# A recommendation tower on one core: another order for the first loads, look-ups and table splits

## The edit

In the loads, the dense input of the first half is sent after the third table instead of after the ninth, and the ids of look-ups 5, 6 and 7 are sent between tables 5 to 8. On TensorE the first half's steps change: no batch is turned after the third look-up, and two are left for behind the fifth. On ScalarE a look-up's result is copied before the next table is rounded, at one table after each of the look-ups 0, 1, 2, then 5 and 6, then 7, and table 8 after tile 0's last round of products. On VectorE a look-up's masks are written before a table is lowered. The rounding and lowering of the weights move from behind look-up 5 to behind look-up 6. Nothing of the arithmetic changes.

```diff
-UPPER_AT = {(0, 0): [2], (1, 0): [3], (1, 1): [4], (2, 0): [5], (3, 0): [6], (3, 1): [7], (4, 1): [8]}
-LOWER_AT = {(0, 0): [1], (1, 0): [2], (1, 1): [3], (2, 1): [4], (3, 0): [5], (4, 0): [6, 7, 8]}
+UPPER_AT = {0: [2], 1: [3], 2: [4], 3: [5, 6], 4: [7]}
+LOWER_AT = {(0, 0): [1], (1, 0): [2], (2, 0): [3], (3, 0): [4], (3, 1): [5, 6], (4, 1): [7, 8]}
@@ def first_steps():
+    turns = iter(range(len(FIRST_BATCHES)))
     for n in range(FIRST):
         yield "L", n, 0
-        if n == FIRST - 1:
-            yield "T", 0, n
         yield "L", n, 1
-        yield "T", 0, n + n // (FIRST - 1)
+        if n != 2:
+            yield "T", 0, next(turns)
+    for b in turns:
+        yield "T", 0, b
@@ sync
             load_idx(sp, 0)
-            for i in range(NL):
-                if i < IDS:
-                    load_ids(sp, i)
-                elif i < FIRST:
+            for i in range(IDS):
+                load_ids(sp, i)
+                load_table(i)
+            load_dense(sp, 0)
+            load_idx(sp, 1)
+            for i in range(IDS, FIRST):
+                next_ids(sp, i)
+                load_table(i)
+            for i in range(FIRST, NL):
+                load_table(i)
+                if i < FIRST + IDS:
                     next_ids(sp, i)
-                elif i == FIRST + 2:
-                    next_ids(sp, FIRST)
-                load_table(i)
-                if i == IDS:
-                    load_idx(sp, 1)
             load_idx(sp, 2)
-            for v in range(FIRST + 1, FIRST + IDS):
-                next_ids(sp, v)
-            load_dense(sp, 0)
@@ scalar
                     if i == 1:
                         take_lookup(n)
-                        if n == FIRST:
+                        for j in UPPER_AT.get(n, []):
+                            upper_table(j)
+                        if n == FIRST + 1:
                             upper_weights()
-                    for j in UPPER_AT.get((n, i), []):
-                        upper_table(j)
                 elif kind == "G":
                     take_round(n, i)
+                    if n == 0 and i == ROUNDS - 1:
+                        upper_table(NL - 1)
@@ vector
-                    lowered = LOWER_AT.get((n, i), [])
-                    if i == 0:
-                        for j in lowered:
-                            lower_table(j)
                     if n + 1 < len(LOOKS):
                         mask(n + 1, i)
-                    if i == 1:
-                        for j in lowered:
-                            lower_table(j)
-                    if n == FIRST and i == 1:
+                    for j in LOWER_AT.get((n, i), []):
+                        lower_table(j)
+                    if n == FIRST + 1 and i == 1:
                         lower_weights()
```

## What the kernel has to compute

```python
# 26 tables: 9 of them with 1000 or 1250 rows are looked up on TensorE in this kernel
e = jnp.stack([tbl_0[ids[:, 0]], ..., tbl_25[ids[:, 25]]], axis=1)      # 2048 x 26 x 128
combined = jnp.concatenate([e, r_dense_x[:, None, :]], axis=1)          # 2048 x 27 x 128
interact = jnp.einsum('bfd,bgd->bfg', combined, combined)
z = interact[:, TRIU_I, TRIU_J]                                         # 351 pairs
h = jnp.concatenate([z, r_dense_x], axis=1)                             # 2048 x 479
h = jnp.maximum(h @ W_top1 + b_top1, 0.0)                               # 512
h = jnp.maximum(h @ W_top2 + b_top2, 0.0)                               # 256
y = h @ W_top3
```

## The kernel as it stood

| | |
|---|---|
| median of 3 runs | 432.01 us (431.56 to 434.28) |
| profiled execution, its time / its span | 427.99 us / 426.2 us |
| TensorE busy | 360.5 us, 85% of the span |
| VectorE, ScalarE, GpSimd busy | 216.5, 191.4, 284.6 us |
| mean granted clock of TensorE | 0.956 |
| gathers on GpSimd | 286, 280.2 us busy, 102.1 us idle before them, 79.4 of it issue |

### Profiler output for the unedited kernel

The page is one execution under the profiler, slowest core; times in us unless marked ns, Lnnn a source line. Parts: engine busy times, 40 slices in busy tenths (PEclk is TensorE's granted clock), DMA queues, the critical chain, the costliest instruction groups (busy, mean ns, idle before and its releaser), DMA issues.

```text
span 426.2 us, 8387 instructions
## 1 busy us (share of the span) xinstructions
PE 360.5 (85%) x3058; PEld 344.0 (81%) x3058; DVE 216.5 (51%) x649; ACT 191.4 (45%) x425; POOL 284.6 (67%) x299
## 2 busy tenths in 40 slices
PE   0663567979999999989999999899799999898446
PEld 0653567979999998979998999889798999797345
DVE  4575257773567365635667356616565547311011
ACT  2344252445444544455544544454444553465313
POOL 6777775777777767777677767776767767770200
PEclk9887598999999999999999999999999999999959
DMA  7878543343444445344444435334444433331100
GB/s 169 191 220 215 164 96 84 95 114 96 100 110 104 104 103 92 100 119 106 87 98 113 106 89 117 102 87 102 94 100 107 113 85 96 93 84 40 39 12 0
DMA packets 36010, 44.21 MB, mean 104 GB/s; under 512 B 18678, under 2 KB 28367, under 8 KB 35970
## 3 DMA queue, kind: packets, MB, share of 16 engines
q0 software_dynamic: 9440, 19.01, 21.2%
q1 hardware_dynamic: 26375, 24.63, 21.1%
q10 hardware_dynamic: 155, 0.05, 0.1%
HBM read 38.10 MB, written 5.55 MB: 102 GB/s over the span
## 4 chain that ended last, share of the span: by engine, by line
PE 52%; DMA 15%; SPq 14%; ACT 7%; issue 5%; DVE 3%; POOL 3%; ACTq 1%; POOLq 0%; DVEq 0%
PE look_ps L499 21%; PE gram_ps L515 20%; SPq L364 9%; DMA products<-gram 5%; DMA ids_b<-in_ids_t 5%; SPq L343 4%; PE turn_ps L483 3%; POOL rows L465 3%; DMA dense_x<-in_dense_t 2%; PE shared_ps L523 2%; DVE masks L725 2%; PE shared_ps L525 2%; PE shared_ps L524 2%; DMA rows<-in_tbl,idx 2%; DMA pairs<-products 2%
## 5 line engine op out<-in xcount | busy, mean ns | idle before, releaser
L465 POOL DMA_INDIRECT rows<-in_tbl,idx x286 | 280.2, 980 | 102.1 <-issue 79.4
L725 DVE TENSOR_SCALAR masks<-ids_b,row_no 125x256 fp32r<-125x256 int32 x570 | 175.0, 373 | 80.8 <-PE look_ps L499 58.0
L499 PE MATMUL look_ps<-masks,table_hi 125*128 125x256 f32 x570 | 154.5, 304 | 24.6 <-DVE masks L725 9.9
L499 PE MATMUL look_ps<-masks,table_lo 125*128 125x256 f32 x570 | 145.7, 288 | 0.0
L499 PEld LDWEIGHTS look_ps<-masks,table_hi 125*128 125x128 f32 x570 | 112.1, 197 | 29.8 <-issue 21.8
L499 PEld LDWEIGHTS look_ps<-masks,table_lo 125*128 125x128 f32 x570 | 112.4, 197 | 0.0
L515 PE MATMUL gram_ps<-xt 128*104 128x104 f32 x1024 | 102.4, 258 | 9.3 <-ACT xt L612 9.3
L515 PEld LDWEIGHTS gram_ps<-xt 128*104 128x104 f32 x1024 | 99.4, 174 | 13.1 <-ACT xt L612 13.1
L634 ACT COPY gram<-gram_ps 104x832 f32<-104x832 f32 x64 | 54.6, 853 | 69.5 <-PE gram_ps L515 65.9
L483 PE MATMUL turn_ps<-ident,rows 128*128 128x128 f32 x286 | 46.3, 279 | 16.8 <-ACT xt L612 10.4
L612 ACT COPY xt<-turn_ps 128x512 f32<-128x512 f32 (+2 forms) x82 | 43.8, 535 | 36.2 <-PE turn_ps L483 35.3
(11 more groups left out here) (37 smaller groups left out, 186.5 us busy)
## 6 DMA issues: line engine op xcount, KB each, us to landing
ids_b<-in_ids_t SPq DMA_DIRECT2D x65, 125.0 KB
products<-gram SPq DMA_DIRECT2D x62, 84.5 KB
rows<-in_tbl,idx POOLq DMA_INDIRECT x286
xt<-in_tbl SPq DMA_DIRECT2D x4, 560.0 KB
stage<-in_tbl SPq DMA_DIRECT2D x3, 448.0 KB
dense_x<-in_dense_t SPq DMA_DIRECT2D x8, 128.0 KB
gram<-in_tbl SPq DMA_DIRECT2D x2, 448.0 KB
stage<-in_w1z SPq DMA_DIRECT2D x1, 768.0 KB, 6.2
```

The lines of the kernel that those rows point to most:

```text
L465: pool.indirect_dma_start(rows[:, m % RING, k, :], None, tables[f], bass.IndirectOffsetOnAxis(ap=idx[:, t, f:f + 1], axis=0),).then_inc(s_ ...
L499: last = nc.tensor.matmul(look_ps[:, 0:HS], (table_hi, table_lo)[part][:, table_at[f] + e * PART[f] + k, :], masks[:, e, k, :], start=firs ...
L725: last = nc.vector.tensor_scalar(masks[:, e, k, :], ids_b[:, v % IDS, :], row_no[:, row_kind[LOOKED[f]], at:at + 1], None, ALU.is_equal)
```

## Timing with the edit

The kernel now needs 1.6% less time.

| | before | changed |
|---|---|---|
| median of 12 runs | 432.51 us | 426.53 us |
| ratio to before | | 0.9842 (95% interval 0.9801 to 0.9883) |
| profiled execution, its time / its span | 427.99 / 426.2 us | 424.94 / 423.1 us |
| mean granted clock in it | 0.956 | 0.967 |
| TensorE busy in it | 360.5 us | 360.6 us |

The change makes the kernel 1.6% faster by the ratio and 6 us by the medians.

A forecast was written before the change was run, and what follows sets the result against it. The prediction took TensorE to bound the steady stage (busy 190.67 of 200 us), with GpSimd's gathers close behind. Its terms, 6 - 1.8 + 2 = 6 us, rounded, gave 426.5 us, 8 times in 10 between 423.0 and 431.0.

The forecast's parts named there:

- The mechanism: Tile 0's first products: TensorE waits for the dense input, landing 9.93 us after issue; sent third, that wait goes.
- The start of the products at 41.5: Tile 0: table 7's rounding near 38 us, three batches of turn and copy behind it, products 6 us earlier.
- Table 8's rounding behind tile 0's products: After tile 0's last round: table 8's lowering delays the next masks by some 1.8 us.
- The weights' lowering one look-up later: Before tile 1: the lowering moves to where TensorE has more ready, giving back about 2 us.
- That the shift passes through to the end: Steady stage: it follows TensorE, not GpSimd's gathers, so the gain is kept, less perhaps a microsecond.
- The rival for the other side: Late table 7 blocks ScalarE, last three batches past 47 us; about 437 us; slower by over 1% given 0.07.

## Afterwards

### Why the prediction was right, and which of its terms were not

The prediction was 426.5 us, 423 to 431, with the gain from the end of the wait for the dense input; 426.53 us was measured. The mechanism holds. That the number came out so close is luck: the term for the products' earlier start (6 us) was too small by 1 us, those for table 8 (a loss of 1.8) and the weights (a gain of 2) together too favourable by 2.2 us, and about 1.2 us more were gained late in the kernel than the sum had.

**The main cause.** In the kernel before, the pair products of the first tile of samples (tile 0) wait for the dense input, the last of the first loads before the weights. It takes 9.9 to 10.3 us to land in three traces, at 46.7, 49.4 and 48.3 us, while TensorE has done its last turn by 41.3 us at the latest. The products then start at 47.6, 50.4 and 49.2 us (mean 49.1); in the changed kernel they start at 42.0. That is 7 us on the mean. Sent third, at 5.5 us, the load took 10.8 us too, in the kernel with this alone changed, but had landed by 16.3 us, some 25 us before it was needed. With the dense input sent early and nothing else changed the kernel took 427.2 us instead of 433.2 (ratio 0.989, 0.982 to 0.996). The order of the other steps counts too: with all of it changed but the dense input sent last, it took 428.2 us (0.991, 0.988 to 0.995), and with both the ratio is 0.984. Alone they come to 1.1 and 0.9%, together to 1.6%, so they overlap or just add up; the intervals don't tell. The new order alone ends most of the same wait: the dense input is then issued at 36.3 us and lands at 41.8, and the products start at 42.7. It also shortens the way to the last turned rows: with the dense input early but the old order the products started at 44.5 us, behind table 8's rounding, which waited for its load.

**The start of the products at 41.5.** The prediction put table 7's rounding near 38 us, three batches of turn and copy behind it, and the products at 41.5. The trace has 37.07 and 42.01, and two variants of the changed kernel, with table 8 rounded earlier and with the weights rounded one look-up earlier, 42.13 and 42.14. This step was right, and so was the limit that it named as next in line, the copy of the last turned rows. The 6 us of gain it gave were sized against a trace of before that was 1.6 to 2.8 us earlier at this point than the two taken later; the step is worth 7.

**Table 8's rounding behind tile 0's products, put at a loss of 1.8 us.** It is more: rounding, lowering and masks stand in a row (51.18 to 55.06 us) before the second look-up behind the products can start. With table 8 rounded ahead of the products instead, that look-up followed 2.3 us sooner, and the next tile's (tile 1's) products came 3.1 us sooner (69.83 against 72.96 us); most of the rest is TensorE's clock, whose granted level was 1.00 from 46 to 48 us in that trace against 0.84, and 1.00 from 56 to 58 us against 0.72. The term was mis-sized: what it cost is 2.3 us in the way to that look-up.

**The weights' lowering one look-up later, put at a gain of 2 us.** This step was wrong. With the weights rounded and lowered one look-up earlier again, and all else of the change kept, tile 1's products started at 72.91 us against 72.96, and the kernel took 425.9 us, with an interval of its ratio (0.978 to 0.992) that holds the changed kernel's. The masks behind the lowering come late at either place: the wait only moves by one look-up, which is then done ahead of the lowering instead of after it, or the other way round. The prediction took a look-up that is done sooner for time won.

**What the two terms make together.** From tile 0's products to tile 1's the kernel before took 28.1, 29.1 and 29.6 us and the changed one 31.0: a loss of 2.0 us on the mean where the prediction had a gain of 0.2. So 7.0 less 2.0 leaves 5 us at tile 1. The table term explains this loss with room to spare: with table 8 rounded early the same stretch takes 27.7 us, 1.2 less than before, and what gives that microsecond isn't shown. Where the prediction had 6 + 0.2 = 6.2 us, the spans have a mean of 429.3 us before and 423.1 after, again 6.2; the remaining 1.2 us arise after tile 1's start, where the traces of one kernel differ by 2 us among themselves, and no experiment explains them.

**That the shift passes through to the end.** Right: from tile 1's products to the end it took 350.5 to 352.5 us before, 350.1 in the changed kernel, and 349.1 to 352.0 in the four kernels with parts of the change or one step moved, though the eight traces entered that stage up to 9.6 us apart. TensorE's load in the steady stage is unchanged (190.67 and 189.53 us busy of 200, at the full clock), and nothing in these times shows GpSimd's gathers becoming the limit.

**The rival for the other side,** ScalarE held by a late table 7 until past 47 us: ScalarE waited for it for 3.54 us and TensorE for up to 5.0 us behind ScalarE's copies, but the table landed at 37.0 us, 4.94 us after its issue. The order of the waits was as feared, its size was not.

### What to carry to other kernels

An input that is small but needed by the first dependent stage belongs ahead of the bulk loads that are needed one by one; what its early place costs the others has to be looked for in their rows (here nothing that shows in the table behind it: table 7's rounding starts at 37.07 us with the dense input third and at 37.21 with it last). When a wait is removed, count what is next in line on every engine, since the sum ends there, and test an engine's long single steps (here 2.9 us of rounding weights and 3.5 us of lowering them) by whether moving them changes anything that is not already waiting. A step that is moved behind a long stretch of work is not free there if the next stretch waits for it: rounding a table behind the products cost 2.3 us, and ahead of them it kept nothing waiting. One profiled execution may lie 1% off the median: before sizing a gain to half a per cent from it, compare its own time with the median, and where it can be had, take another.

### What the runs showed of the hardware

The load of the dense input, 128 KB, took 10 us here, and a quarter of that later. While it was awaited, the DMA engines were full, as a window of the kernel before shows (length; busy us of TensorE's matmuls, its weight loads, VectorE, ScalarE, GpSimd; granted clock, DMA share, GB/s; TensorE is idle and its clock at the lower level):

```profile
40.00:46.00 6.00, 0.00 (x0) 0.00 (x0) 3.93 (x9) 1.26 (x1) 4.78 (x5) 0.50 0.99 286
```

In the list of DMA issues of the kernel with the new order alone, the dense input still last, the eight loads of the dense input took a median of 2.4 us from issue to landing (the last figure). Seven of them come later than the first half; in the steady stage the DMA engines are 0.4 busy:

```profile
dense_x<-in_dense_t SPq DMA_DIRECT2D x8, 128.0 KB, 2.4
```

Sent third, among the first tables' loads, the first half's dense input took 10.8 us as well (in the kernel before with this load alone moved). That it took 5.46 us at the end of the new order's loads, in one trace, and 9.9 to 10.3 at the end of the old one's isn't explained: the ids of two look-ups no longer stood just ahead of it, but their 250 KB at the 286 GB/s of that window are an estimated 0.9 us. The weights were issued right behind it in both. The Trainium skill, page "DMA: Bandwidth & Descriptors", section "Queues, rings and completion order", states that a DMA engine takes descriptors in ring order but that completion isn't in order of issue; the traces fit the first half, since the dense input lands after the table issued ahead of it (which is rounded from 41.50 us, where the dense input lands at 48.3, in the third trace of the kernel before); no run here shows a completion out of order.

Tile 0's 64 products took between 7.72 and 8.96 us in these traces, where tile 1's take 4 x 1.47 = 5.9 us. They start after TensorE has been idle for most of several microseconds, at the lower of its clocks (0.50 granted at their start, 1.2 GHz), and their length varies with the moment of the rise. In the second trace of the kernel before they started at 50.35 us, the granted clock was 1.00 from 54 to 56 us, and they took 7.79 us; in the third they started at 49.21, the clock was still 0.69 from 54 to 56 us, and they took 8.95. The Trainium skill, page "TensorE: Matmul & The Clock Gate", section "What's actually happening", says that the array's clock is halved when it idles; the window above, with TensorE idle and 0.50 granted, agrees. The change didn't remove this: the changed kernel's first products take 8.30 us, those of before 7.8 to 9.0.
